# Second attention of a two-layer vision tower: five tiles in work at once, weighted sums in two chains, gathers in another order

## The chip, the core and the metric

One core of a Trainium2 chip runs the whole kernel. The time is that of the device, in microseconds (us), median of several runs. The engines are TensorE (PE, with its weight loads PEld), VectorE (DVE), ScalarE (ACT), GpSimd (POOL) and SyncE (SP), which here only issues transfers.

## The reference

Sixteen images of 49 tokens, 256 wide, pass through two layers. The change touches the join between them and the attention of the second:

```python
h = _L0_tok_ref(x, ...)
h = h + _L0_attn_ref(_layernorm(h), ...)
h = h + _L0_ffn_ref(_layernorm(h), ...)      # 32 experts, 8 for each token
h = h + _L1_attn_ref(_layernorm(h), ...)
h = h + _L1_ffn_ref(_layernorm(h), ...)      # 8 experts and a shared one
...
def _L1_attn_ref(x, wq, bq, wk, bk, wv, bv, wo, bo, gamma, beta):
    Q, K, V = x @ wq + bq, x @ wk + bk, x @ wv + bv
    Q, K, V = (y.reshape(B * H, S, D) for y in (Q, K, V))     # a plain reshape
    attn = softmax(einsum('bqd,bkd->bqk', Q, K) / sqrt(D))
    ctx = einsum('bqk,bkd->bqd', attn, V).reshape(B, S, E)
    out = ctx @ wo + bo + x
    return (out - mean(out)) * rsqrt(var(out) + 1e-5) * gamma + beta
```

## The kernel before

The tokens are 8 tiles (TILES) of two images, with 64 of the 128 partitions for each; H holds the running stream. Each engine has a program of its own, and semaphores join them. In VectorE's program steps.do is an instruction followed by a wait for its own end; steps.mark is the instruction without the wait.

The first layer's expert part ends with the results of every expert in device memory (DRAM). POOL gathers, for each tile and each of the 8 ranks k, the rows of the tokens (L1367, gather_rank); rank k can be gathered once expert 31 - k is stored. gather_early gathers tiles 0 to 2, gather the rest, into three buffers. VectorE's combine (L928) adds the eight gathered rows, each with its weight, to H, one after the other.

The second attention then goes per tile through these links:

- statistics of the stream (L937, L939), root on ScalarE (L1238), normed rows N (L945, L946), turned by TensorE (L1659), copied by ScalarE (L1242), multiplied with wqkv1 (project_rows, L1458), bias added by VectorE (add_qkv_bias, L954);
- since the reference reshapes plainly, a head's rows are another cut of the flat array: SP stores q, k and v to DRAM (L554) and loads queries and keys (L568, four transfers) and values (L577, four) in the new cut;
- TensorE turns queries and keys (L1675), VectorE masks key pairs (L961), ScalarE copies queries (L1246), TensorE makes the scores (L1458 with operands room and QK), VectorE takes the maximum (L968) and subtracts it (L969), ScalarE takes exponentials (L1250);
- TensorE turns the probabilities (L1697), ScalarE copies (L1254), TensorE attends (L1458, VB and PRT), VectorE scales (L976, L977), SP stores and loads once more (L583, L591);
- TensorE turns the results (L1714) and projects them with wo1; VectorE adds the residual (L983), takes statistics, finishes the stream (L991 to L994), takes statistics again and makes the final rows (L999, L1002); TensorE turns them (L1726) and makes the router's logits; ScalarE copies these (L1271), and POOL splits the rows into a high and a low part (L1397). L1123 is a table load of ScalarE asked for by hand (exponential or root).

The order of every engine is written out by hand as one loop over tiles, in which pass t works on tiles t (scores to scaling), t + 2 and t + 3 (sums, statistics, qkv) and t - 1, t - 2 (projection, final rows, router). The turn of queries and keys also waits for z_ready of an earlier tile, since it shares a buffer of PSUM with the projection. After the loop the router's choice is computed on VectorE and the last expert part runs.

## Time and profile before

| | us |
|---|---|
| median of 3 runs | 559.66 (559.58 to 560.79) |
| profiled execution, its time | 563.59 |
| its span, first to last instruction | 561.8 |
| busy in the span: PE, DVE, ACT, POOL | 406.5, 365.4, 251.9, 243.6 |
| first weighted sum of the second layer's input | 284.2 |
| last router logits copied | 470.8 |

The page's mean granted TensorE clock is 0.83 of full speed. The stage that the change touches lies between the last two rows. A row of a timeline gives the start, the duration, engine, line of the kernel, operation, output and inputs, how many instructions are merged, and in brackets how long the engine was idle before it and what released it. A matmul in f32 is recorded as two.

### The profile page before, as it was taken

To read this page: it belongs to the slowest core of one execution; us is meant where nothing else is said; L and a number is where in the kernel's file an instruction comes from. 1 tells how busy PE (TensorE), PEld (TensorE's weight loads), DVE (VectorE), ACT (ScalarE), POOL (GpSimd) and SP (SyncE) were. 2 spreads that over 40 slices of the span, in tenths; PEclk is the share of its full clock that TensorE was granted. 3 is DMA by queue.
4 is the path that set the end of the run, shared out by engine and by line. 5 is a ranking of instruction groups with operands and counts; after the bars stand their busy time and mean duration, and the time that the engine had idled before them with its cause. 6 is when DMAs were issued, how large, how long until landed. Compare 5 with 4: busy or idle time off the path is not lost.

```text
span 561.8 us, 9849 instructions
## 1 busy us (share of the span) xinstructions
PE 406.5 (72%) x3221; PEld 353.3 (63%) x3221; DVE 365.4 (65%) x841; ACT 251.9 (45%) x491; POOL 243.6 (43%) x243
## 2 busy tenths in 40 slices
PE   5899989865279999999915554663763456679991
PEld 4778877644179999999902233432443335679991
DVE  5667777664689999999945666556654425444442
ACT  1245555444348888888700242524334435122220
POOL 0104666655534544455678872474301005234410
PEclk9999999785579999999967677756766765889997
DMA  8995111111358999999663685545424111133201
GB/s 291 407 400 198 66 60 58 57 51 59 98 164 278 303 313 316 320 321 316 220 187 100 121 127 79 111 82 88 96 41 55 16 14 57 59 97 115 102 0 57
DMA packets 102238, 82.85 MB, mean 147 GB/s; under 512 B 69406, under 2 KB 74942, under 8 KB 102078
## 3 DMA queue, kind: packets, MB, share of 16 engines
q1 hardware_dynamic: 96062, 69.58, 42.4%
q0 software_dynamic: 6144, 12.87, 7.5%
q8 instruction: 17, 0.28, 0.2%
q14 instruction: 15, 0.12, 0.1%
HBM read 56.40 MB, written 29.94 MB: 154 GB/s over the span
## 4 chain that ended last, share of the span: by engine, by line
PE 50%; DVE 18%; DMA 10%; issue 7%; POOL 5%; ACT 4%; SPq 4%; DVEq 0%; POOLq 0%; ACTq 0%
PE psum L1458 38%; PE psum L1777 4%; DVE H L928 3%; POOL room L1367 2%; POOL spare L1367 2%; PE psum L1600 2%; DMA qkv_flat<-work 2%; SPq L568 2%; DMA ctx_flat<-CX 1%; PE psum L1506 1%; SPq L577 1%; DMA room<-comb_flat 1%; PE psum L1469 1%; DMA room<-expert_results,used_slots 1%; DMA y_rows<-ctx_flat 1%
## 5 line engine op out<-in xcount | busy, mean ns | idle before, releaser
L1458 PE MATMUL psum<-N_high,w_high 128*128 128x256 f32 (+1 forms) x264 | 84.4, 320 | 4.1 <-DVE N_low L873 3.0
L1341 POOL DMA_INDIRECT expert_rows<-row,slots x64 | 63.4, 991 | 50.1 <-issue 27.3
L1348 POOL TENSOR_TENSOR w_low<-gu_w,w_high 128x768 fp32r<-128x768 f32 x30 | 55.6, 1853 | 61.9 <-ACT w_high L1165 61.9
L1458 PE MATMUL psum<-N_low,w_high 128*128 128x256 f32 (+1 forms) x264 | 81.5, 309 | 0.0
L1458 PE MATMUL psum<-N_high,w_low 128*128 128x256 f32 (+1 forms) x264 | 80.8, 306 | 0.0
L1367 POOL DMA_INDIRECT spare<-expert_results,used_slots x48 | 50.4, 1050 | 13.9 <-issue 13.3
L1458 PEld LDWEIGHTS psum<-N_high,w_high 128*128 128x128 f32 x264 | 52.5, 199 | 4.4 <-issue 4.4
L1458 PEld LDWEIGHTS psum<-N_low,w_high 128*128 128x128 f32 x264 | 52.6, 199 | 0.0
L1458 PEld LDWEIGHTS psum<-N_high,w_low 128*128 128x128 f32 x264 | 52.5, 199 | 0.0
L1123 ACT ACT_TABLE_LOAD x35 | 44.9, 1283 | 9.2 <-DMA tok_b<-in_tok_b 8.6
L1458 PE MATMUL psum<-wqkv,NT 128*128 128x512 f32 (+1 forms) x64 | 35.8, 723 | 0.9 <-ACT NT L1242 0.9
L1458 PE MATMUL psum<-dn_high,hid_high 128*128 128x256 f32 x128 | 35.2, 286 | 1.6 <-DVE dn_low L886 1.6
L1458 PE MATMUL psum<-dn_low,hid_high 128*128 128x256 f32 x128 | 34.8, 282 | 0.0
L1458 PEld LDWEIGHTS psum<-NT,spare 128*128 128x128 f32 x256 | 30.6, 197 | 1.4 <-ACT NT L1134 0.7
L928 DVE SCALAR_TENSOR_TENSOR H<-spare,weights,H 128x256 f32<-128x256 f32 x48 | 23.3, 485 | 12.3 <-DMA spare<-expert_results,used_slots 10.9
L1458 PE MATMUL psum<-NT,spare 128*128 128x98 f32 x256 | 30.7, 277 | 0.5 <-ACT NT L1134 0.5
L1458 PEld LDWEIGHTS psum<-wqkv,NT 128*128 128x128 f32 x64 | 17.1, 281 | 18.4 <-issue 16.1
L1165 ACT CAST w_high<-gu_w 128x768 fp32r<-128x768 f32 x32 | 26.6, 834 | 3.7 <-DMA gu_w<-in_gu_w 2.6
L1458 PE MATMUL psum<-room,QK 32*64 32x98 f32 x256 | 7.7, 378 | 27.5 <-ACT QK L1246 27.5
L1406 POOL CAST w_high<-gu_w 128x512 fp32r<-128x512 f32 (+1 forms) x18 | 9.4, 523 | 40.4 <-PE psum L1777 30.9
L1600 PE MATMUL psum<-const,xrows 128*128 128x128 f32 x128 | 20.2, 282 | 9.0 <-DMA xrows<-expert_rows 9.0
L1389 POOL TENSOR_TENSOR residual<-N,bo 128x256 f32<-128x256 f32 x8 | 6.0, 748 | 47.0 <-DVEq L985 47.0
(217 smaller groups left out, 1077.4 us busy)
## 6 DMA issues: line engine op xcount, KB each, us to landing
gu_w<-in_gu_w SPq DMA_DIRECT2D x32, 384.0 KB, 4.2
expert_rows<-zeros SPq DMA_DIRECT2D x2, 4096.0 KB, 23.1
dn_w<-in_dn_w SPq DMA_DIRECT2D x32, 256.0 KB, 3.4
xrows<-expert_rows SPq DMA_DIRECT2D x32, 256.0 KB, 3.7
expert_results<-y_rows SPq DMA_DIRECT2D x32, 256.0 KB, 3.6
gu_w<-in_w SPq DMA_DIRECT2D x9, 384.0 KB, 3.1
room<-comb_flat SPq DMA_DIRECT2D x4, 784.0 KB, 5.7
qkv_flat<-work SPq DMA_DIRECT2D x8, 384.0 KB, 2.7
```

Of the source, the lines that this page charges most:

```text
L568: sp.dma_start(QK_rows[t % 2][SLOT * im:SLOT * im + SLOT, n, :].rearrange("q (h d) -> q h d", d=HD), head_rows(t, im, n)).then_inc(qk_load ...
L928: ins = nc.vector.scalar_tensor_tensor(stream, gathered_rows[t % 3][:, k, :], weights[:, t, k:k + 1], stream, ALU.mult, ALU.add)
L1123: nc.scalar.activation(table_of[:, n:n + 1], cols("eps"), function)
L1165: nc.scalar.copy(gu_high[u][:], gu_w[u][:].rearrange("p k n -> p (k n)")).then_inc(gu_high_ready, 1)
L1341: pool.indirect_dma_start(table, bass.IndirectOffsetOnAxis(ap=slots[:, t, k:k + 1], axis=0), row[t % 2][:], None, bounds_check=E0 * ROWS - ...
L1348: nc.gpsimd.tensor_tensor(gu_low[u][:], gu_w[u][:].rearrange("p k n -> p (k n)"), gu_high[u][:].bitcast(F32), ALU.subtract).then_inc(gu_lo ...
L1367: pool.indirect_dma_start(gathered_rows[t % 3][:, k, :], None, results[0:rows, :], bass.IndirectOffsetOnAxis(ap=used_slots[:, t, k:k + 1], ...
L1389: nc.gpsimd.tensor_tensor(residual[t % 3][:], N[t % 2][:], bo1[:], ALU.add)
L1406: nc.gpsimd.tensor_copy(high, w1[u][:, lo:hi]).then_inc(high_step, 1)
L1458: mm = nc.tensor.matmul(dst, a, b, start=(n == 0), stop=(n == len(terms) - 1))
L1600: mm = nc.tensor.transpose(bank(u, 0)[:, f * CAP + c * P:f * CAP + (c + 1) * P], xrows[u][:, c, f * P:(f + 1) * P], cols("ident"))
L1777: mm = nc.tensor.matmul(psum[:, 4 + at // 2, (at % 2) * D:(at % 2 + 1) * D], a, b, start=False, stop=True, skip_group_check=True)
```

## The change

The work on each tile stays what it is, but for these: the eight weighted sums become two alternating chains (even ranks into the stream, odd ranks into the gathered row of rank 7) and one more addition; the two statistics of a pass follow each other without a wait between; the matmul for queries and keys together is split in one for queries and one for keys, with the scores between. The prologue is gone, and one loop over passes gives every engine links of up to five tiles: t (sums to qkv), t - 1 (queries and keys to shifted scores), t - 2 (exponentials to scaled heads), t - 3 (projection to final rows), t - 4 (router). SP stores qkv last in a pass and loads queries, keys and values first in the next. POOL takes the early gathers in the order in which experts end, zeroes the hidden buffers late, and splits the first two weight sets after the rows of tiles 4 and 5. TensorE's, VectorE's and ScalarE's old loops, which stand in the listing above, are removed.

```diff
@@ -591,18 +594,15 @@
-            for t in range(2):
-                store_qkv(t)
-                load_queries_and_keys(t)
-                load_values(t)
-            for t in range(TILES):
-                if t + 2 < TILES:
-                    store_qkv(t + 2)
-                    load_queries_and_keys(t + 2)
-                move_results(t)
-                if t + 2 < TILES:
-                    load_values(t + 2)
-                load_results(t)
+            for t in range(TILES + 2):
+                if among(t - 1):
+                    load_queries_and_keys(t - 1)
+                    load_values(t - 1)
+                if among(t - 2):
+                    move_results(t - 2)
+                    load_results(t - 2)
+                if among(t):
+                    store_qkv(t)
...
@@ -920,21 +920,31 @@
             def combine(t):
 
                 stream = H[:, t, :]
+                rows = [gathered_rows[t % 3][:, k, :] for k in range(TOP0)]
+                other = rows[TOP0 - 1]
                 if t > 0:
                     ve.wait_ge(gathered[t % 3], 16 * TOP0 * (t // 3 + (1 if t % 3 else 0)))
                 for k in reversed(range(TOP0)):
                     if t == 0:
                         ve.wait_ge(rank_moved[k], 32)
-                    ins = nc.vector.scalar_tensor_tensor(stream, gathered_rows[t % 3][:, k, :], weights[:, t, k:k + 1],
-                                                         stream, ALU.mult, ALU.add)
-                    if k > 0:
-                        steps.do(ins)
-                steps.do(ins)
+                    w = weights[:, t, k:k + 1]
+                    if k == TOP0 - 1:
+                        ins = nc.vector.tensor_scalar(other, rows[k], w, None, ALU.mult)
+                    else:
+                        total = other if k % 2 else stream
+                        ins = nc.vector.scalar_tensor_tensor(total, rows[k], w, total, ALU.mult, ALU.add)
+                    steps.mark(ins)
+                    if k < TOP0 - 1 and k > 0:
+                        steps.wait_but_newest()
+                steps.wait()
+                steps.do(nc.vector.tensor_tensor(stream, stream, other, ALU.add))
                 ve.sem_inc(combined, 1)
 
...
@@ VectorE
+            for t in range(TILES + 3):
+                if among(t):
+                    combine(t)
+                if among(t - 3):
+                    add_residual(t - 3)
+                if among(t):
+                    row_stats(H[:, t, :], stats_n)
+                if among(t - 3):
+                    row_stats(Z[(t - 3) % 2][:], stats_z)
+                if among(t):
+                    (steps.wait_but_newest if among(t - 3) else steps.wait)()
+                    moments_of(stats_n, moments_n, var_n)
+                if among(t - 3):
+                    steps.wait()
+                    moments_of(stats_z, moments_z, var_z)
+                    scale_residual(t - 3)
+                if among(t):
+                    new_rows(t)
+                if among(t - 3):
+                    finish_stream(t - 3)
+                if among(t - 2):
+                    scale_heads(t - 2)
+                if among(t - 3):
+                    steps.wait()
+                    row_stats(H[:, t - 3, :], stats_h)
+                if among(t - 1):
+                    key_pairs(t - 1)
+                if among(t - 3):
+                    steps.wait()
+                    moments_of(stats_h, moments_h, var_h)
+                if among(t - 1):
+                    largest_scores1(t - 1)
+                if among(t - 3):
+                    final_rows(t - 3)
+                if among(t - 1):
+                    shift_scores(t - 1)
+                if among(t):
+                    add_qkv_bias(t)
...
@@ ScalarE
+            for t in range(TILES + 4):
+                if among(t - 2):
+                    exponentials1(t - 2)
                     load_table(ACT.Sqrt)
+                if among(t - 3):
+                    copy_results(t - 3)
+                if among(t - 2):
+                    copy_probs1(t - 2)
+                if among(t - 4):
+                    copy_final_rows(t - 4)
+                    high_final_rows(t - 4)
+                if among(t):
+                    root_of(t, var_n, moments_n, dev_n, root_n)
+                if among(t - 3):
+                    root_of(t - 3, var_z, moments_z, dev_z, root_z)
+                if among(t):
+                    copy_rows(t)
+                if among(t - 1):
+                    copy_queries(t - 1)
+                if among(t - 3):
+                    root_of(t - 3, var_h, moments_h, dev_h, root_h)
+                if among(t - 1):
                     load_table(ACT.Exp)
...
@@ GpSimd
+            for k in (7, 6, 5, 4, 3):
                 gather_early(0, k)
+            for k in (2, 1, 0):
+                gather_early(1, k + 5)
+                gather_early(0, k)
+            for k in reversed(range(5)):
                 gather_early(1, k)
             for k in reversed(range(TOP0)):
                 gather_early(2, k)
             pool.wait_ge(late_loaded, 16 * len(late))
+            for t in range(TILES + 4):
+                if among(t + 3):
+                    gather(t + 3)
+                if among(t):
+                    residual_rows(t)
+                if among(t - 4):
+                    split_rows(t - 4)
+                if t == TILES - 4:
+                    for x in hid1_high + hid1_low:
+                        ins = nc.gpsimd.tensor_copy(x[:].rearrange("p t i q -> p (t i q)"), zeros[:, 0:HT * P])
+                    ins.then_inc(pool_setup, 1)
+                if among(t - TILES) and t < TILES + 2:
                     split_weights(t - TILES, 0, t - TILES, False)
...
@@ TensorE
-            def project_rows(t):
+            def project_queries(t):
-                product(psum[:, 0, 0:2 * D], [(NT[t % 2][:, f, :], wqkv1[:, f, 0:2 * D]) for f in range(KD)])
+                product(psum[:, 0, 0:D], [(NT[t % 2][:, f, :], wqkv1[:, f, 0:D]) for f in range(KD)])
+
+            def project_keys_and_values(t):
+                product(psum[:, 0, D:2 * D], [(NT[t % 2][:, f, :], wqkv1[:, f, D:2 * D]) for f in range(KD)])
...
+            for t in range(TILES + 4):
+                if among(t - 2):
+                    turn_probs1(t - 2)
+                if among(t - 3):
+                    turn_results(t - 3)
+                if among(t - 4):
+                    turn_final_rows(t - 4)
+                if among(t - 3):
+                    project_results(t - 3)
+                if among(t - 4):
+                    route(t - 4)
+                if among(t - 2):
+                    attend(t - 2)
+                if among(t):
+                    turn_rows1(t)
+                if among(t - 1):
+                    turn_queries_and_keys(t - 1)
+                if among(t):
+                    project_queries(t)
+                if among(t - 1):
+                    score_pairs(t - 1)
+                if among(t):
+                    project_keys_and_values(t)
```

**SP, one steady pass.** qkv_flat<-work is the store of q, k, v, work<-qkv_flat the loads of queries and keys, VB those of values, ctx_flat<-CX the store of results, y_rows their load. Before:

```order
L554 DMA qkv_flat<-work 128x3x256
L568 DMA work<-qkv_flat 64x16x16 x4
L583 DMA ctx_flat<-CX 49x16x16 x2
L577 DMA VB<-qkv_flat 64x8x16 x4
L591 DMA y_rows<-ctx_flat 49x256 x2
```

After:

```order
L557 DMA qkv_flat<-work 128x3x256
L571 DMA work<-qkv_flat 64x16x16 x4
L580 DMA VB<-qkv_flat 64x8x16 x4
L586 DMA ctx_flat<-CX 49x16x16 x2
L594 DMA y_rows<-ctx_flat 49x256 x2
```

The loads of values now stand directly behind those of queries and keys, and the store and load of results behind both; the pass begins with the loads of the tile whose store ended the pass before.

**TensorE, one steady pass.** const is the identity of a turn: N are the new rows, work queries and keys, y_rows results, PR probabilities, row the final rows; room,QK are scores, VB,PRT the attended values. Before:

```order
L1659 MATMUL psum<-const,N 128x128 x2
L1458 MATMUL psum<-room,QK 64x98 x16
L1458 MATMUL psum<-wqkv,NT 128x512 x2
L1458 MATMUL psum<-wqkv,NT 128x256 x2
L1714 MATMUL psum<-const,y_rows 128x128 x2
L1697 MATMUL psum<-const,PR 128x128 x8
L1458 MATMUL psum<-wo,CXT 128x256 x2
L1726 MATMUL psum<-const,row 128x128 x2
L1458 MATMUL psum<-VB,PRT 64x34 x16
L1458 MATMUL psum<-router_w,CXT 128x8 x2
L1675 MATMUL psum<-const,work 128x128 x4
```

After:

```order
L1722 MATMUL psum<-const,PR 128x128 x8
L1739 MATMUL psum<-const,y_rows 128x128 x2
L1751 MATMUL psum<-const,row 128x128 x2
L1480 MATMUL psum<-wo,CXT 128x256 x2
L1480 MATMUL psum<-router_w,CXT 128x8 x2
L1480 MATMUL psum<-VB,PRT 64x34 x16
L1681 MATMUL psum<-const,N 128x128 x2
L1700 MATMUL psum<-const,work 128x128 x4
L1480 MATMUL psum<-wqkv,NT 128x256 x2
L1480 MATMUL psum<-room,QK 64x98 x16
L1480 MATMUL psum<-wqkv,NT 128x256 x4
```

A pass now starts with the probabilities, results and final rows of older tiles, and the scores stand between queries and the rest of qkv.

**VectorE, from the new rows N to the shifted scores.** Before:

```order
L945 RECIPROCAL rstd_n<-dev_n 128x1
L946 TENSOR_SCALAR N<-H,moments_n,rstd_n 128x256
L976 RECIPROCAL rden<-psum 128x16
L977 TENSOR_TENSOR CX<-psum,rden 128x256
L991 SCALAR_TENSOR_TENSOR Z<-Z,moments_z,gamma 128x256
L993 RECIPROCAL rstd_z<-dev_z 128x1
L994 SCALAR_TENSOR_TENSOR H<-Z,rstd_z,H 128x256
L937 BN_STATS stats_h<-H 128x6
L939 BN_AGGR moments_h<-stats_h 128x2
L999 RECIPROCAL rstd_h<-dev_h 128x1
L1002 TENSOR_SCALAR row<-H,moments_h,rstd_h 128x256
L961 TENSOR_TENSOR room<-psum,const 128x392
```

After:

```order
L956 TENSOR_SCALAR N<-H,moments_n,rstd_n 128x256
L1012 RECIPROCAL rstd_z<-dev_z 128x1
L1013 SCALAR_TENSOR_TENSOR H<-Z,rstd_z,H 128x256
L993 RECIPROCAL rden<-psum 128x16
L994 TENSOR_TENSOR CX<-psum,rden 128x256
L945 BN_STATS stats_h<-H 128x6
L971 TENSOR_TENSOR room<-psum,const 128x392
L949 BN_AGGR moments_h<-stats_h 128x2
L981 TENSOR_REDUCE top<-psum 128x16
L1017 RECIPROCAL rstd_h<-dev_h 128x1
L1020 TENSOR_SCALAR row<-H,moments_h,rstd_h 128x256
L986 TENSOR_TENSOR room<-psum,top 128x784
```

The key pairs (room<-psum,const) and the maximum (top) now stand before the final rows (rstd_h, row), and the shift after them.

## Rows read from the trace of the kernel before

**Rows 1.** Timeline of 398 to 420 us, one pass; columns as described above.

```profile
398.47 0.96 DVE L954 TENSOR_TENSOR work<-psum,bqkv 128x768 f32<-128x768 f32 x1 [2.92 <-PE psum L1458]
...
399.45 0.38 SPq L554 DMA_DIRECT2D qkv_flat<-work  x1
...
402.03 2.73 SPq L568 DMA_DIRECT2D work<-qkv_flat  x4
...
406.19 1.09 PE L1675 MATMUL psum<-const,work 128*128 128x128 f32 x4 [3.90 <-DVEq L985]
...
410.73 1.28 ACT L1123 ACT_TABLE_LOAD   x1
...
412.54 0.96 PE L1458 MATMUL psum<-room,QK 32*64 32x98 f32 x32 [4.05 <-ACT QK L1246]
...
413.44 5.25 PE L1458 MATMUL psum<-wqkv,NT 128*128 128x512 f32 x8
...
413.61 0.97 DVE L968 TENSOR_REDUCE top<-psum 128x16 f32<-128x784 f32 x1 [1.77 <-PE psum L1458]
...
414.62 0.97 DVE L969 TENSOR_TENSOR room<-psum,top 128x784 f32<-128x784 f32 x1
...
418.73 0.96 DVE L954 TENSOR_TENSOR work<-psum,bqkv 128x768 f32<-128x768 f32 x1 [3.14 <-PE psum L1458]
```

**Rows 2.** Waits of 324 to 420 us: total, times, longest.

```profile
PE psum L1458 <- ACT QK L1246: 17.0, 5, 4.4
```

**Rows 3.** Timeline: first loads and their turn, qkv and turns elsewhere.

```profile
307.91 2.86 SPq L568 DMA_DIRECT2D work<-qkv_flat  x4
...
313.18 1.12 PE L1675 MATMUL psum<-const,work 128*128 128x128 f32 x4 [4.22 <-DMA work<-qkv_flat]
...
305.24 0.41 PE L1659 MATMUL psum<-const,N 128*128 128x128 f32 x2 [1.69 <-DVE work L954]
...
306.11 2.85 PE L1458 MATMUL psum<-wqkv,NT 128*128 128x512 f32 x8 [0.46 <-ACT NT L1242]
...
347.45 0.66 PE L1675 MATMUL psum<-const,work 128*128 128x128 f32 x4
```

**Rows 4.** Timeline, VectorE: two independent operations; the eight sums of a tile.

```profile
315.50 0.41 DVE L946 TENSOR_SCALAR N<-H,moments_n,rstd_n 128x256 f32<-128x256 f32 x1
...
315.83 0.95 DVE L954 TENSOR_TENSOR work<-psum,bqkv 128x768 f32<-128x768 f32 x1
...
380.47 4.13 DVE L928 SCALAR_TENSOR_TENSOR H<-spare,weights,H 128x256 f32<-128x256 f32 x8 [1.28 <-DMA spare<-expert_results,used_slots]
```

**Rows 5.** Timeline: start of the stage, and its tail.

```profile
292.68 0.99 POOL L1367 DMA_INDIRECT spare<-expert_results,used_slots  x1 [0.30 <-issue]
...
295.47 0.48 DVE L928 SCALAR_TENSOR_TENSOR H<-spare,weights,H 128x256 f32<-128x256 f32 x1 [2.92 <-DMA spare<-expert_results,used_slots]
...
299.20 4.35 PE L1458 MATMUL psum<-wqkv,NT 128*128 128x512 f32 x8 [0.46 <-ACT NT L1242]
...
445.75 0.97 DVE L969 TENSOR_TENSOR room<-psum,top 128x784 f32<-128x784 f32 x1
...
453.95 0.99 SPq L583 DMA_DIRECT2D ctx_flat<-CX  x2
...
457.80 0.62 SPq L591 DMA_DIRECT2D y_rows<-ctx_flat  x2
...
470.62 0.17 ACT L1271 COPY logits<-psum 128x8 f32<-128x8 f32 x1 [0.63 <-PE psum L1458]
```

**Rows 6.** Stretches: us, PE, PEld, DVE, ACT, POOL busy, PEclk, DMA share; landings of qkv_flat.

```profile
362.00:366.00 4.00, 0.25 (x3) 0.16 (x2) 3.38 (x8) 1.95 (x4) 0.00 (x0) 0.71 0.62 58
...
380.00:390.00 10.00, 3.81 (x45) 2.67 (x43) 8.22 (x21) 3.39 (x9) 3.39 (x6) 0.71 0.46 72
390.00:400.00 10.00, 7.50 (x53) 4.86 (x54) 4.16 (x8) 4.00 (x8) 6.91 (x7) 0.61 0.53 109
...
DMA to landing us min/median/max: 2.6/3.0/4.5
```

More of the change, by code:

```diff
@@ L110, in wait, with wait_but_newest @@
         self.eng.wait_ge(self.sem, self.base + self.n)
+    def wait_but_newest(self):
+        self.eng.wait_ge(self.sem, self.base + self.n - 1)
 def vit_tower(nc, dram, out):
@@ L927, in combine, with row_stats, moments_of @@
                         ve.wait_ge(rank_moved[k], 32)
-                    ins = nc.vector.scalar_tensor_tensor(stream, gathered_rows[t % 3][:, k, :], weights[:, t, k:k + 1],
-                                                         stream, ALU.mult, ALU.add)
-                    if k > 0:
-                        steps.do(ins)
-                steps.do(ins)
+                    w = weights[:, t, k:k + 1]
[9 more added lines that the diff above has]
+                steps.do(nc.vector.tensor_tensor(stream, stream, other, ALU.add))
                 ve.sem_inc(combined, 1)
-            def moments_of(src, stats, moments, ready):
+            def row_stats(src, stats):
                 ve.sem_inc(passed, 1)
-                steps.do(nc.vector.bn_stats(stats[:], src))
+                steps.mark(nc.vector.bn_stats(stats[:], src))
+            def moments_of(stats, moments, ready):
                 ve.sem_inc(passed, 1)
@@ L961, in key_pairs, with score1_views, largest_scores1, shift_scores @@
                 nc.vector.tensor_tensor(KB1[t % 2], keys, mask, ALU.mult).then_inc(kb1_ready, 1)
-            def shift_scores(t):
-                ve.wait_ge(scored1, t + 1)
+            def score1_views(t):
                 sc = psum[:, 4:8, 0:4 * S].rearrange("p r (m k) -> p r m k", k=S)
                 sm = SM[t % 2][:].rearrange("p (r m) k -> p r m k", r=4)
-                mx = top[t % 2][:].rearrange("p (r m) -> p r m", r=4)
-                steps.do(nc.vector.tensor_reduce(mx, sc, AX.X, ALU.max))
+                return sc, sm, top[t % 2][:].rearrange("p (r m) -> p r m", r=4)
+            def largest_scores1(t):
+                ve.wait_ge(scored1, t + 1)
+                sc, sm, mx = score1_views(t)
+                steps.mark(nc.vector.tensor_reduce(mx, sc, AX.X, ALU.max))
+            def shift_scores(t):
+                sc, sm, mx = score1_views(t)
+                steps.wait()
                 nc.vector.tensor_tensor(sm, sc, repeat(mx, S), ALU.subtract).then_inc(shifted1, 1)
@@ L1003, in final_rows @@
                                         ).then_inc(n3_ready, 1)
[L1005 to L1031 removed]
+            for t in range(TILES + 3):
[26 more added lines that the diff above has]
+                if among(t - 3):
+                    steps.wait()
+                    moments_of(stats_h, moments_h, var_h)
[7 more added lines that the diff above has]
+                    add_qkv_bias(t)
@@ L1433, in _ @@
             pool.wait_ge(late_loaded, 16 * len(late))
-            for x in hid1_high + hid1_low:
-                ins = nc.gpsimd.tensor_copy(x[:].rearrange("p t i q -> p (t i q)"), zeros[:, 0:HT * P])
-            ins.then_inc(pool_setup, 1)
-            residual_rows(0)
-            gather(3)
-            residual_rows(1)
-            for t in range(TILES + 2):
-                if t + 2 < TILES:
-                    residual_rows(t + 2)
-                if t >= 2:
-                    split_rows(t - 2)
-                if t + 4 < TILES:
-                    gather(t + 4)
-                if t >= TILES:
+            for t in range(TILES + 4):
[10 more added lines that the diff above has]
+                if among(t - TILES) and t < TILES + 2:
                     split_weights(t - TILES, 0, t - TILES, False)
```

94 lines of the change are left out of this document (6 added, 88 removed).

## Prediction

> **What bounds the kernel now.** I read the rows around one repetition first, then the waits, then the clock. One pass of the second attention takes 20.3 us: the bias addition L954 runs at 398.47 and again at 418.73 [rows 1]. Follow what leads from one to the other. DVE goes on to the eight weighted sums of another tile (4.13 us [rows 4]) and only then adds the residual; TensorE stood behind that (z_ready) and turns queries and keys at 406.19. ScalarE waits for DVE's last statistics, loads the table of exponentials (1.28 us, 410.73) and only then copies the queries; the scores run at 412.54, the maximum at 413.61, the shift at 414.62, and the matmuls of a later tile's qkv, begun behind the scores, take 5.25 us and end the pass [rows 1]. The transfers are not in this: a tile stored at 399.45 and loaded from 402.03 on is turned two passes later [rows 1]. The waits say the same: from 324 to 420 us TensorE waits 17.0 us in five places for the query copy [rows 2]. No engine is full: in the 20 us from 380 to 400 TensorE is busy 3.81 + 7.50 = 11.3, DVE 8.22 + 4.16 = 12.4, POOL 3.39 + 6.91 = 10.3 [rows 6]. So a pass is a chain with waits on each side, and its price is latency.
>
> **Part 1, the pass order (PE, DVE, ACT, SP).** A tile now has its links in five passes, and every engine starts a pass with what an earlier pass made ready. I take the time b at which the bias addition of tile t-1 starts, and ask when that of tile t can start. The store issues at b + 0.98 (398.47 to 399.45), the first load 2.58 later (402.03) [rows 1]. From first load to the turn that waited for it alone are 5.27 us (307.91 to 313.18) [rows 3]. Turning tile t-1 can thus begin at b + 8.83: the trip through DRAM, hidden before by two passes, comes onto the chain, while sums, residual and table load leave it. No order within a pass shortens it. What follows in the new order:
> - At TensorE's high clock: turn 0.66 [rows 3]; queries of tile t, a third of the 1536 columns that take 2.85, so 0.95 [rows 3]; scores start at b + 10.45, the maximum 1.07 later, at 11.52; then the small reciprocal and the final rows now stand before the shift, which costs 0.5 over the 1.01 between maximum and shift, shift at 13.07, 0.9 to the bias: **14.0 us**. Keys and values (1.9) end at 13.3 and are hidden.
> - At the low clock: turn 1.09, queries a third of 5.0 (1.67), scores at b + 11.6 to 12.55, then keys and values 3.3, so bias at **15.9 us**. The cover of keys and values is gone there.
> What else must fit before b + 8.83? Exponentials (0.9), transposes of probabilities, projection, router and attended values together take about 5 us high and 7.7 low (an estimate: part of the 11.3 us of TensorE [rows 6] and the copies between them), new rows then end about b + 7.0 to 7.8 and are turned before 8.5. DVE: 12.4 us of work before [rows 6], 1 us less with part 2, against a pass of 14: off the chain, with 2 to 3 us to spare. SP: its own round is 0.4 + 2.58 + 2.7 (queries and keys [rows 1]) + about as much for the four value loads + 3.85 from moving results to loading them (453.95 to 457.80 [rows 5]) + 0.7 = 13.0 us, under 14.0 but close. The results issued last land in 2 to 3 us, about when TensorE wants them.
>
> Which clock? In [rows 6] the stretch 362 to 366 has a mean of 0.71 with TensorE busy only in its first 0.25 us, so it fell about 1.5 us after its last matmul; a gap of 1.69 (idle before 305.24 [rows 3]) was survived. The new pass has two gaps of about 1.5 us before the turns. That is on the edge, so I take three passes of five at 14.0 and two at 15.9: **14.8 us** a pass.
>
> **Part 2, weighted sums in two chains.** Eight waiting sums take 4.13 us, 0.516 each; two operations that don't depend on each other start 0.33 apart (315.50 and 315.83) [rows 4]. Two alternating chains cost 8 x 0.33 + 0.2 + 0.52 = 3.4 us against 4.4 with its gap. The ends are -1.0 us if both chains overlap and +0.5 if nothing does and the ninth operation is simply added; I take the first, which is the nearest row. Either way the sums end before b + 5 and the tile's new rows before b + 8.8: in a pass this is worth nothing. In the first pass its last addition costs 0.5. Statistics in pairs likewise save about 0.3 us a pass off the chain.
> Here the Trainium skill speaks against the change: VectorE: DVE Perf Modes, section The DRAIN you can't avoid, has every operation start only when the pipe is empty, with the same total for eight copies with and without a semaphore after each. By it the sums cost 0.5 us more a tile instead of 1.0 less and the total is later by 0.5 (first pass only); the row at 315.83, which starts before the 0.41 us of 315.50 are over, disagrees with it.
>
> **Part 3, gathers in the order experts end.** All 24 early gathers run back to back on POOL, 1.3 us each; the fourteenth, of rank 0 of tile 0, runs at 292.68 [rows 5], so the last at about 306. The order changes nothing of that total, but that one moves to the eleventh place, to about 289.4 with half a microsecond of waiting for experts that end later. Its sum then ends 295.95 - 2.7 = 293.3, and the first qkv, 299.20 + 4.35 = 303.55 before, ends at 300.9 [rows 5]. Setting hidden buffers to zero (four casts of POOL) moves behind the gather of tile 7, where POOL has slack: 0. POOL's pass is eight gathers of 1.3 and some 2.3 of small work, 12.8, and its gathers are one or two passes ahead: hidden.
>
> **The sum.** Tile 0: bias 301.0, store 302.0, loads 304.8, turn 310.1, scores 312.9 (low clock), bias of tile 1 at 316.5. The second pass starts cold, 15.0: 331.5. Five passes to the bias of tile 7: 331.5 + 5P. Then the drain: turn + 8.8, scores + 10.2, shift of tile 7 ended + 13.8; before, from that point (445.75 + 0.97 = 446.72) to the last logits (470.62 + 0.17 = 470.79) are 24.1 us [rows 5]; the new order sets router and projection before the attended values, and these wait for copies behind a table load, + 2: 26. The last logits come at 371.3 + 5P. With P = 14.8: 445.3, against 470.79: **-25.5 us**. Of these the five passes and the second give most, the start 3. What comes after hangs on the last logits by the same wait and keeps its 91.0 us (561.8 - 470.8); the splits of the first two weight sets move ahead of it, but TensorE waited for rows there, not for them: 0.
> Profiled execution: 563.59 (span 561.8), so about 538.1 there (span 536.3). The median of the three runs is 559.66, 3.9 under the profiled one; the same gain gives **534.2 us**.
>
> **The rivals.**
> 1. *Transfers slow down.* The same small-packet loads come every 14.8 instead of 20 us. The engines' share was 0.46 and 0.53 from 380 to 400 and landings of these loads lie between 2.6 and 4.5 us, median 3.0 [rows 6]. Value loads now follow straight behind those of queries and keys, and the store of results behind both. If the 5.27 grow by 1 to 3 us, P is 16 to 18 and the gain 19.5 to 9.5: 540.2 to 550.2. For it: shares will be about 0.7. Against it: the 5.27 were measured with value loads and gathers in flight. The Trainium skill, DMA: Bandwidth & Descriptors, section Latency and other measured facts, has the access latency of HBM at 0.2 us on average and 2 us at high load; that is this rival's direction, and by its 1.8 us twice in the chain (store, load) P would be 18.4, an estimate, and the time 552.
> 2. *The clock stays high throughout* and hand-offs are as tight as in the rows: P 14.0 or a little less (13.4 if landings shorten after the last gather): gain 29.5 to 32.5, 527.2 to 530.2.
> 3. *The clock never rises*: P 15.9, gain 20: 539.7. Against it, each pass has some 5 us of TensorE work in a row, and in the rows the clock rises within that.
> 4. *Slower than before.* SP is one queue: in it the loads of results wait for the store of results, and the next tile's store stands behind both. If that store lands behind the value loads' packets, every pass is SP's round of 13.0 plus the excess. It decides from P = 19.9 (371.3 + 5P = 470.8), an excess of 6.9 us over the usual 2.9 us wait; at 9 us it gives 22 and the time is 570. In the tail, with no value loads between, the wait was 3.85 from issue to issue, and no landing row is near 9 us.
> 5. *The change does not do what it says*: the two chains gain nothing because each operation waits anyway. Worth 0 to 0.5 us, since they are off the chain.
>
> **How the numbers follow.** Forecast (P 14.3 to 15.6, 531 to 538.5): 0.45. Rival 1: 0.22. Rival 2: 0.16. Rival 3: 0.12. Rival 4: 0.03; the rest, 0.02, is no difference. Low end 526 covers rival 2 and a further 1 us in the start; high end 547 covers rival 3 and most of rival 1. Faster by over 0.2% (about 1.1 us, what a measurement of this kernel can tell from no change): 0.95; within: 0.02; slower: 0.03.
>
> **What would show it.** Bias additions of neighbouring tiles 14 to 16 us apart. TensorE's turn of queries and keys waits for a load, not for z_ready, in most passes; if not, the chain is another. Scores start about 1.6 to 2.8 us after that turn. TensorE's turn at 0.66 us means the high clock there, 1.1 the low. Weighted sums start 0.33 us apart; the first qkv ends near 301. The stretch from the last logits to the end stays 91 us. I am wrong if the wait ahead of the turn exceeds 5.3 us after the first load, if SP is never idle in a pass, or if DVE waits for nothing.

## The result

| | before | after |
|---|---|---|
| median of four runs | 560.14 us (559.58 to 560.79) | 546.50 us (546.31 to 546.68) |
| span of the profiled execution | 561.8 | 544.8 |
| PE, DVE, ACT, POOL busy | 406.5, 365.4, 251.9, 243.6 | 404.5, 363.7, 250.0, 242.6 |
| last router logits copied | 470.79 | 457.97 |
| from there to the end | 91.0 | 86.8 |

The ratio is 0.9756, 95% interval 0.9739 to 0.9773: faster by 2.4%, 13.6 us. The forecast was 534.2 with a range of 526 to 547. The time lies at the slow end of it, 0.5 us inside, in the territory of the first rival (540.2 to 550.2). No engine works much less than before; what fell is waiting.

One pass of the kernel after, from the timeline (it answers to [rows 1]):

```profile
336.38 0.96 DVE L964 TENSOR_TENSOR work<-psum,bqkv 128x768 f32<-128x768 f32 x1 [0.45 <-PE psum L1480]
337.37 0.39 SPq L557 DMA_DIRECT2D qkv_flat<-work  x1
340.11 3.01 SPq L571 DMA_DIRECT2D work<-qkv_flat  x4
346.42 1.12 PE L1700 MATMUL psum<-const,work 128*128 128x128 f32 x4 [1.92 <-DMA work<-qkv_flat]
349.17 0.96 PE L1480 MATMUL psum<-room,QK 32*64 32x98 f32 x32
350.06 2.98 PE L1480 MATMUL psum<-wqkv,NT 128*128 128x256 f32 x8
350.23 0.97 DVE L981 TENSOR_REDUCE top<-psum 128x16 f32<-128x784 f32 x1 [2.01 <-PE psum L1480]
351.64 0.97 DVE L986 TENSOR_TENSOR room<-psum,top 128x784 f32<-128x784 f32 x1
353.07 0.96 DVE L964 TENSOR_TENSOR work<-psum,bqkv 128x768 f32<-128x768 f32 x1 [0.47 <-PE psum L1480]
```

The chain is the one forecast. The tile stored at 337.37 is loaded from 340.11 on and turned in the same pass, by a TensorE that waits for the load. TensorE waits nowhere for the residual's sum any more. What the pass takes is another matter: 16.69 us here. The eight bias additions L964 start at 301.26, 318.81, 336.38, 353.07, 367.71, 385.50, 401.32 and 417.73, so the five passes from the third to the eighth take 81.35 us, 16.27 each, where 14.8 was forecast and the same five additions took 95.3 before. From the waits over the whole span, and from the view of qkv_flat:

```profile
PE psum L1700 <- DMA work<-qkv_flat: 16.4, 6, 4.0
```

```profile
DMA to landing us min/median/max: 2.2/3.1/4.5
```

TensorE waited for these loads in six turns of eight, up to 4.0 us. From the first load to the turn the eight tiles take 6.76, 7.02, 6.31, 5.22, 7.93, 6.05, 6.01 and 5.24 us. Ahead of the turns at 5.22 and 7.93 TensorE waited not for loads but for the new rows N, 3.25 and 5.50 us: VectorE's path to N is a close second to the trip. Landings are hardly longer than before (2.6/3.0/4.5 in [rows 6]).

The stretches show the clock (columns as in [rows 6]; of the turns, seven of eight take 1.06 to 1.12 us, the low level, and only one 0.69):

```profile
320.00:330.00 10.00, 1.82 (x34) 1.30 (x34) 5.12 (x15) 1.83 (x5) 7.84 (x9) 0.74 0.81 142
330.00:340.00 10.00, 8.90 (x72) 6.54 (x72) 6.13 (x12) 5.39 (x8) 8.01 (x9) 0.75 0.63 134
390.00:400.00 10.00, 6.74 (x79) 4.96 (x79) 6.09 (x17) 3.24 (x8) 2.24 (x4) 0.66 0.56 51
400.00:410.00 10.00, 6.05 (x60) 4.48 (x59) 9.32 (x23) 5.34 (x12) 1.15 (x2) 1.00 0.44 78
```

The granted clock is 1.00 from 400 to 410 us, yet the turn at 410.88, behind a wait of 1.62, takes 1.12 again: in this kernel the clock rises in the work after a turn and falls in the wait before the next. The longest pass, 17.79 us, has this in it (timeline, VectorE and GpSimd):

```profile
368.84 0.95 DVE L935 SCALAR_TENSOR_TENSOR H<-room,weights,H 128x256 f32<-128x256 f32 x1
369.38 0.99 POOL L1416 TENSOR_TENSOR residual<-N,bo 128x256 f32<-128x256 f32 x1
...
370.34 0.91 POOL L1417 TENSOR_TENSOR H<-H,beta 128x256 f32<-128x256 f32 x1
...
371.21 0.87 POOL L1424 TENSOR_TENSOR N_low<-CXT,N_high 128x98 fp32r<-128x98 f32 x2
371.45 2.57 DVE L935 SCALAR_TENSOR_TENSOR room<-room,weights 128x256 f32<-128x256 f32 x1
...
372.03 1.16 POOL L1467 CAST hid_high<-zeros 128x512 fp32r<-128x512 f32 x2
373.14 1.35 POOL L1467 CAST hid_low<-zeros 128x512 fp32r<-128x512 f32 x2
...
375.09 0.47 DVE L935 SCALAR_TENSOR_TENSOR H<-room,weights,H 128x256 f32<-128x256 f32 x1
...
378.62 0.41 DVE L956 TENSOR_SCALAR N<-H,moments_n,rstd_n 128x256 f32<-128x256 f32 x1
...
379.08 0.69 PE L1681 MATMUL psum<-const,N 128*128 128x128 f32 x2 [5.50 <-DVE N L956]
...
379.56 1.06 PE L1700 MATMUL psum<-const,work 128*128 128x128 f32 x4
```

Weighted sums that take 0.47 us elsewhere take 0.94 to 0.95, and one 2.57, while GpSimd works without a gap from 369.38 to 374.5. The new rows come at 378.62 and the turn, which had only them to wait for, at 379.56.

### The profile page after: what moved, and what is told of

Its sections match the earlier page's. It is cut to its first block, busy times and chain, and to the rows that moved or that the text cites. A ratio compares the mean times of both kernels' runs of the same rounds, so it can differ in the third digit from the quotient of the medians.

```text
span 544.8 us, 9913 instructions
## 1 busy us (share of the span) xinstructions
PE 404.5 (74%) x3253; PEld 357.4 (66%) x3253; DVE 363.7 (67%) x849; ACT 250.0 (46%) x491; POOL 242.6 (45%) x243
## 4 chain that ended last, share of the span: by engine, by line
PE 49%; DVE 23%; DMA 13%; issue 6%; SPq 3%; ACT 3%; DVEq 0%; POOL 0%; POOLq 0%; ACTq 0%
PE psum L1480 36%; DMA work<-qkv_flat 4%; PE psum L1801 4%; DMA qkv_flat<-work 3%; SPq L571 2%; DVE y_rows L868 2%; PE psum L1622 2%; PE psum L1700 2%; PE psum L1528 1%; DMA gate_w<-in_gate_w 1%; DVE work L964 1%; DVE N_low L873 1%; PE psum L1491 1%; DVE work L860 1%; DVE H L935 1%
## 5 line engine op out<-in xcount | busy, mean ns | idle before, releaser
L1480 PE MATMUL psum<-N_high,w_high 128*128 128x256 f32 (+1 forms) x264 | 83.3, 315 | 3.3 <-DVE N_low L873 2.2
L1394 POOL DMA_INDIRECT spare<-expert_results,used_slots x48 | 49.2, 1024 | 19.0 <-issue 12.5
L1480 PEld LDWEIGHTS psum<-N_low,w_high 128*128 128x128 f32 x264 | 51.5, 195 | 0.0
L1480 PE MATMUL psum<-wqkv,NT 128*128 128x256 f32 x96 | 37.5, 551 | 0.5 <-ACT NT L1271 0.5
L1681 PE MATMUL psum<-const,N 128*128 128x128 f32 x16 | 4.7, 390 | 37.2 <-DVE N L956 37.2
L1480 PEld LDWEIGHTS psum<-wqkv,NT 128*128 128x128 f32 x96 | 25.9, 288 | 6.9 <-issue 1.4
L1681 PEld LDWEIGHTS psum<-const,N 128*128 128x128 f32 x16 | 2.0, 178 | 38.6 <-DVE N L956 26.5
L1433 POOL CAST w_high<-gu_w 128x512 fp32r<-128x512 f32 (+1 forms) x18 | 9.5, 528 | 39.8 <-PE psum L1801 26.6
L1238 ACT CAST hid_high<-work 128x512 fp32r<-128x512 f32 x32 | 19.9, 622 | 15.2 <-DVE work L860 15.0
```

The lines of the kernel that those rows point to most:

```text
L1238: nc.scalar.copy(hid_high[u], hid[u]).then_inc(hid_high_ready, 1)
L1394: pool.indirect_dma_start(gathered_rows[t % 3][:, k, :], None, results[0:rows, :], bass.IndirectOffsetOnAxis(ap=used_slots[:, t, k:k + 1], ...
L1480: mm = nc.tensor.matmul(dst, a, b, start=(n == 0), stop=(n == len(terms) - 1))
```

## The experiments

Each was timed beside the kernel before, on four chips in all. There the kernel before took 562.1 to 562.6 us, about 2 more than in the result above, and runs of one kernel lay up to 11.5 us apart. The kernel after was not timed beside them, so totals that an expectation sets against 546.5 are better compared by the ratio, and even that roughly: "values behind" has the passes of the kernel after and yet an interval wholly below the change's. Differences between variants are therefore read from the traces, one profiled execution each. "Five passes" is the time from the third bias addition to the eighth: 95.3 before, 81.35 after. In three variants with nearly the pass of the kernel after it is 81.16, 81.27 and 81.59, which shows how much of it is scatter.

**Two chains alone**, on the kernel before:

```diff
+                    steps.mark(ins)
+                    if k < TOP0 - 1 and k > 0:
+                        steps.wait_but_newest()
+                steps.wait()
+                steps.do(nc.vector.tensor_tensor(stream, stream, other, ALU.add))
```

> The kernel before with the weighted sums in two chains and nothing else. If sums start 0.39 apart instead of 0.516 and stand on the old pass's chain (bias, sums, residual, z_ready, turn), five passes and the start get about 0.7 us shorter each: 554 to 556.5 against 560.1 for before. If the operations do not overlap (the rule of the pipe that must be empty), the ninth operation adds 0.5 a tile: 563 to 564. If the sums are off the old chain: 560.

Measured: 561.64 us, ratio 0.999 (0.995 to 1.0031), no change; five passes 92.42, 0.58 less for each, in the fastest of its executions (556.71); TensorE still waits up to 3.84 us for VectorE's residual ahead of the turn.

**One chain again**, on the kernel after (the same lines taken out):

> The changed kernel with the old single chain of sums. Theory (the new pass is bound by the trip through DRAM): sums are off the chain, 546.5 to 548 against 546.5. Rival (VectorE's own work bounds the new pass): 1 us a pass for seven passes, 552 to 554.

Measured: 543.55 us, ratio 0.9675 (0.9624 to 0.9727); five passes 83.23, 0.38 more for each; last logits 457.38, no later than the 457.97 of the kernel after. VectorE's own work does not bound the pass, which would have given 552 to 554. The two chains save VectorE some time, but the end of the stage does not feel it.

**Gather order alone**, on the kernel before:

```diff
-            for t in range(2):
-                for k in (7, 6, 5, 4):
-                    gather_early(t, k)
...
+            for k in (7, 6, 5, 4, 3):
                 gather_early(0, k)
```

> The kernel before with the early gathers in the order in which experts end and nothing else. Theory: the first tile's sums end 2.7 us earlier, but the third tile still needs all 24 gathers, which end no earlier: 559.5 to 561 against 560.1. Rival (the start of the first tile sets the stage): 557.4.

Measured: 563.99 us, ratio 1.0036 (0.9996 to 1.0075), no change. Tile 0's rows are ready 3.4 us sooner (L946 at 294.11, 297.52 before), yet its bias addition starts at 303.94 instead of 304.14: in the old order it stands behind the eight sums of tile 1, which end at 302.05, and their statistics. Alone the gather order is worth nothing; what it is worth under the new pass order was not run.

**Splits of the first weight sets late**, on the kernel after:

```diff
-                if among(t - TILES) and t < TILES + 2:
-                    split_weights(t - TILES, 0, t - TILES, False)
+                if t >= TILES + 2:
+                    split_weights(t - TILES - 2, 0, t - TILES - 2, False)
```

> The changed kernel with the first two weight splits of GpSimd back behind the last two tiles' rows, as before. Theory: GpSimd's splits beside the router's small VectorE operations stretched these before (one of 0.2 took 1.2 us, twice), so the stage after the last logits gets longer again: 548.5 to 550.5 against 546.5, with such long operations in its trace. Rival (the stage's length has nothing to do with them): 546.5.

Measured: 548.10 us, ratio 0.9765 (0.9696 to 0.9835), five passes 81.27; the stretch behind the last logits 87.9, against 86.8. Early splits explain 1 us at most of the 4.2 by which that stretch shrank. The kernels with the chains or the gathers alone, which split late too, have 86.9 and 90.1 there, and the variants that split early 85.3 to 89.3. So the early splits are not shown to be worth anything, and most of the 4.2 is not the change's.

**Values behind**, on the kernel after: the value loads follow the store of results, instead of the loads of queries and keys.

```diff
                     load_queries_and_keys(t - 1)
-                    load_values(t - 1)
                 if among(t - 2):
                     move_results(t - 2)
+                if among(t - 1):
+                    load_values(t - 1)
```

> The changed kernel with SP issuing the value loads behind the store of results instead of straight behind the loads of queries and keys. Theory (the value loads in the same rings lengthen the trip: 6.0 to 6.3 us from first load to turn instead of 5.27): trip 5.3, 0.7 us a pass, 541 to 543. Rival (the trip is the four issues of queries and keys and their landing, whatever follows): 546 to 547. Since the move of results waits for scaled heads, values may come late: then 548 or more.

Measured: 546.06 us, ratio 0.9678 (0.9626 to 0.9731); five passes 81.59; from the first load to the turn 7.03, 6.73, 6.19, 5.64 for the first four tiles, where the kernel after has 6.76, 7.02, 6.31, 5.22. Value loads in flight do not lengthen the trip.

**Values first**, on the kernel after: the four value loads ahead of those of queries and keys.

> The changed kernel with the value loads ahead of those of queries and keys: these start 2.7 us later. Theory (trip on the chain of every pass): 2 to 2.7 us for each of seven passes, less where a pass waited for new rows, 561 to 565. Rival (trip not on the chain): under 549.

Measured: 567.13 us, more than expected, ratio 1.0066 (1.0032 to 1.01); five passes 94.57, 2.64 more for each, about the time of four issues (2.73). The first load starts 6.26 to 6.75 after the bias addition instead of 3.55 to 3.92. On the mean the delay put into the trip comes out of the pass nearly one for one: the trip is the chain. Pass by pass it does not: the one that the new rows had held loses nothing (17.43 instead of 17.79), and the others 2.3 to 5.7.

**TensorE kept busy**, on the kernel after. The added products write a bank that nobody reads then:

```diff
+            def stay_busy(t, n):
+                pe.wait_ge(qkv_ready, t)
+                for _ in range(n):
+                    nc.tensor.matmul(psum[:, 0, 0:112], cols("ident"), zeros[:, 0:112], start=True, stop=True)
...
+                if among(t) and t > 0:
+                    stay_busy(t, 10)
                 if among(t):
                     turn_rows1(t)
                 if among(t - 1):
+                    stay_busy(min(t, TILES), 6)
                     turn_queries_and_keys(t - 1)
```

> The changed kernel with 10 and 6 extra 128x112 matmuls of TensorE in its two idle gaps of each pass, into a free bank. Theory (half of the missed time is the low clock at turn, queries and scores: 1.1 instead of 0.66 and 1.9 instead of about 1.0): the turns run at 0.66, a pass loses about 1.3 us, 537 to 540. Rival (the trip alone decides and the clock is hidden by VectorE): 546.5; if the extra work delays the turns: over 548.

Measured: 546.15 us, not the 537 to 540 of the theory, ratio 0.9688 (0.9631 to 0.9745); passes 17.39, 15.22, 15.90, 21.09, 14.89, 13.86, 14.14, so five of them 79.88. Six turns of eight at 0.60 to 0.66. The one bad pass eats the gain, and its timeline shows why:

```profile
367.34 0.75 POOL L1416 TENSOR_TENSOR residual<-N,bo 128x256 f32<-128x256 f32 x1
...
368.02 3.19 DVE L1020 TENSOR_SCALAR row<-H,moments_h,rstd_h 128x256 f32<-128x256 f32 x1
...
369.35 1.16 POOL L1467 CAST hid_high<-zeros 128x512 fp32r<-128x512 f32 x2
370.46 1.22 POOL L1467 CAST hid_low<-zeros 128x512 fp32r<-128x512 f32 x2
371.14 0.96 DVE L986 TENSOR_TENSOR room<-psum,top 128x784 f32<-128x784 f32 x1
```

An operation of 0.41 us elsewhere ends only with GpSimd's run, at 371.2.

**Casts early**, on the kernel after: the four zeroing casts ahead of the loop over the passes.

```diff
+            for x in hid1_high + hid1_low:
+                ins = nc.gpsimd.tensor_copy(x[:].rearrange("p t i q -> p (t i q)"), zeros[:, 0:HT * P])
+            ins.then_inc(pool_setup, 1)
             for t in range(TILES + 4):
```

> The changed kernel with the zeroing of the hidden buffers by GpSimd moved back ahead of the pass loop. Theory (GpSimd's tensor work and VectorE's sums stretch each other: eight sums took 7.4 instead of 3.4 us in that pass, whose turn waited for the new rows): that pass falls from 17.8 to about 16, total 544.5 to 545.5 against 546.5. Rival (the stretch is off the chain): 546.5; if the later gathers then come late: 547.5.

Measured: 544.48 us, ratio 0.965 (0.9601 to 0.97). The pass of 17.79 becomes 15.69, and no pass of the five is over 17.3; the five take 80.32, only 1.0 less, since three others are 0.6 to 0.7 longer and one 0.9 shorter. The casts cost 2.1 us in their pass here. With the casts in place that pass took 17.58 with one chain and 17.63 with the values behind, but 15.91 with the splits late, where GpSimd's run stretched two of the weighted sums and not five: the cost differs from one execution to the next.

**Casts early, and fillers of ten and twelve**:

> The zeroing casts stand ahead of the loop, and TensorE gets ten filler products ahead of the turn of a tile's rows and twelve ahead of the turn of the queries and keys. The fillers write a bank that nobody reads then. If clock and casts are the two causes and they add up: no pass over 18, turns of 0.60 to 0.69 in at least six of eight passes, passes of tiles 5 to 7 near 14.0, those with gathers beside them near 15.2, so bias addition 2 to 7 takes about 2 x 15.4 + 3 x 14.1 = 73, against 81.35 in the changed kernel, and the median lies 5 to 8 below the changed kernel's (ratio to the kernel before near 0.962). If the long pass was a one-off of the execution and not the casts: one pass over 18 again. If the clock does not matter (the passes of 14 without the filler's help): 80 as with the casts alone.

Measured: 540.83 us, ratio 0.9656 (0.96 to 0.9712), five passes 77.68 instead of 73, no long pass. Passes without gathers take 15.2, not 14.0: now the fillers set the pass. In six of eight turns TensorE waits for no load. On its timeline, ten fillers and then twelve:

```profile
385.62 2.48 PE L1678 MATMUL psum<-zeros,const 128*128 128x112 f32 x20
387.95 0.38 PE L1685 MATMUL psum<-const,N 128*128 128x128 f32 x2
388.17 2.83 PE L1678 MATMUL psum<-zeros,const 128*128 128x112 f32 x24
390.83 0.60 PE L1704 MATMUL psum<-const,work 128*128 128x128 f32 x4
```

**Gathers behind the trip**, on the kernel after:

```diff
-                if among(t + 3):
-                    gather(t + 3)
                 if among(t):
                     residual_rows(t)
+                if among(t + 3):
+                    pool.wait_ge(qk_loaded[t % 2], 64 * (t // 2 + 1))
+                    gather(t + 3)
```

> Only the order on GpSimd is changed: in each pass the sum of the residual stands first, then the eight gathers of the tile three ahead wait until the queries' and keys' loads of this tile have landed. If the gathers are what lengthens the trip through DRAM: from first load to turn 5.2 to 5.4 in all passes (5.8 to 7.0 in the changed kernel up to tile 5), passes of tiles 0 to 4 shorter by 0.8 to 1.5 each, the median lower by 4 to 6. If the gathers do not matter for the trip (other traffic, or the low clock of the issuing queue): trips stay at 6 to 7, and the median within 1 of the changed kernel's. If the gathers then come too late for the sums three passes on: waits of VectorE for gathered rows appear and the passes get longer.

Measured: 543.68 us, ratio 0.9666 (0.9616 to 0.9716), five passes 81.16, from the first load to the turn 6.41, 6.56, 5.81, 6.17, 5.66, 6.36, 6.00, 5.17. The shortening to 5.3 did not come: gathers are not what makes the trip 6 us. The kernel after says so too: its last gather is issued at 368.37, and the trips from 389.06 and 404.87 take 6.05 and 6.01. They may add a part in the first three tiles (6.41, 6.56 and 5.81 here, 6.76, 7.02 and 6.31 there), and the run does not clear the trips of them wholly, since the last one or two gathers still run into the next tile's loads. A single issue can be what is long; of the loads that start at 321.4 (durations least, median, most):

```profile
L571 SPq DMA_DIRECT2D work<-qkv_flat x4: 579/674/2032, 321.4 to 324.8; - x4
```

**All three**: casts early, fillers of ten and twelve, gathers behind.

> Casts ahead of the loop, fillers on TensorE, gathers behind the trip, together. If the three terms (clock, casts, gathers beside the trip) are independent: every pass 13.9 to 14.6, bias addition 2 to 7 about 70 to 72, last logits near 443 to 446, median 530 to 536 by the span less about 1.5. If the gathers have no part in it, the same as the kernel with casts and fillers alone, within 1.

Measured: 547.90 us, ratio 0.978 (0.9705 to 0.9855), five passes 82.32, one of them 20.16: worse than without the gathers' wait. Its timeline says why:

```profile
385.90 1.28 POOL L1394 DMA_INDIRECT spare<-expert_results,used_slots  x1 [0.30 <-issue]
387.48 0.99 POOL L1394 DMA_INDIRECT spare<-expert_results,used_slots  x1 [0.30 <-issue]
388.49 0.71 POOL L1424 TENSOR_TENSOR N_low<-CXT,N_high 128x98 fp32r<-128x98 f32 x2
...
389.29 0.37 ACT L1293 COPY CXT<-psum 128x256 f32<-128x256 f32 x1 [2.71 <-POOL N_low L1424]
...
389.71 0.61 PE L1480 MATMUL psum<-router_w,CXT 128*128 128x8 f32 x4 [1.93 <-ACT CXT L1293]
...
391.33 4.04 PE L1679 MATMUL psum<-zeros,const 128*128 128x112 f32 x20
```

The held-back gathers push GpSimd's later work back. ScalarE's copy waited for a split queued behind them, and with it the router and, in TensorE's order, all that follows; the ten fillers behind that wait took 4.04 us, against 2.48 elsewhere.

**Casts early, and fillers of ten and six**, the version to which the runs point:

> As the kernel with casts ahead of the loop and fillers of ten and twelve products, but with ten and six. There seven of eight turns began when the second fillers were done, 10.6 to 10.8 after the bias addition, with no wait for the loads. If those fillers had become the bound: with six the turn begins 9.4 to 10 after the bias addition, the passes without gathers are 13.9 to 14.2 long, those with gathers 14.5 to 15.5, bias addition 2 to 7 takes 72 to 74 (77.68 with twelve, 81.35 in the changed kernel), and the ratio to the kernel before is near 0.955. If the loads land no earlier than that: 76 to 78 as before, with the waits for the loads back. If the long pass of GpSimd's queue beside VectorE returns without the casts, one pass of 18 or more, and about 77 to 79.

Measured: 539.77 us beside 562.57, ratio 0.9567 (0.9514 to 0.9619), the fastest kernel of the study. Its interval lies below that of the change, 0.9739 to 0.9773, and, which says more, below those of one chain and of the values behind, which begin at 0.9624 and 0.9626. The five passes take 75.97, not 72 to 74: 15.08, 18.20, 14.97, 13.86, 13.86. The mean granted clock from 300 to 420 us is 0.92 (0.77 in the kernel after). In the pass of 18.20 the trip was slow: the tile was stored at 349.98 and its first load began 4.26 us later, where the other tiles of this run need 2.6 to 3.1, and the turn came at 361.64. The clock fell behind the wait:

```profile
361.64 0.66 PE L1704 MATMUL psum<-const,work 128*128 128x128 f32 x4 [2.19 <-DMA work<-qkv_flat]
...
363.10 0.96 PE L1479 MATMUL psum<-room,QK 32*64 32x98 f32 x32
363.99 3.18 PE L1479 MATMUL psum<-wqkv,NT 128*128 128x256 f32 x8
```

At the high clock, behind the turn at 391.65, the scores take 0.59 and the keys and values 1.99.

## Why the prediction held in direction and fell short in size

- **The new chain: right.** The store, the loads and the turn set most passes, and the values-first run shows it. The pass order was never run without the rest; that the gain is its own follows from the chains and the gathers, which give none alone, and from the kernel with one chain, which keeps it. In two of the five passes the new rows came last: the forecast had them turned before b + 8.5, and they were at b + 8.4 and 11.4. The drain took 40.24 us (39.8 forecast), the first sums ended at 292.67 (293.3) and the first qkv's bias addition began at 301.26 (301.0). The last agreement is partly luck, as this start lies between 300.65 and 304.84 in the variants with the same gathers.
- **Two chains: nearly right that a pass gains nothing** (0.38 us by the one-chain run). Eight sums and the addition run from 302.13 to 305.70 in the kernel after, 3.6 us, where 3.4 was forecast and eight dependent sums took 4.13 [rows 4]. Starts are 0.39 to 0.40 apart, not 0.33. The Trainium skill (VectorE: DVE Perf Modes, The DRAIN you can't avoid) has the next operation wait for an empty pipe, by which the added ninth operation would have made them slower; the same section adds that an operation which is not held starts earlier. These rows show the second: an operation of 0.48 us is followed after 0.40.
- **The mis-sized term: P, 14.8 forecast, 16.27 measured**, 7.35 us over five passes. From bias addition to turn I had 8.83; the five took 10.04, 8.77, 11.85, 9.61 and 9.56, mean 9.97, which is 5.7 us in all. From turn to bias I had 5.17 and 7.07, so 5.93 in the assumed mix; measured 6.30, 1.9 us in all. (The two make 7.55; 0.2 of it I had given away by rounding the mix of 14.76 up to 14.8.) Within the first part, 3.0 us belong to the one held pass: "where POOL has slack: 0" was wrong, the casts cost up to 2.1 us there, not by GpSimd's time but by what VectorE loses beside it. The rest is the trip itself, 6.0 to 6.3 us from first load to turn where I took 5.27 from one row. That row was a short one: the same first trip in the two other kernels of the old order, chains alone and gathers alone, took 6.69 and 6.82:

```profile
308.25 3.42 SPq L571 DMA_DIRECT2D work<-qkv_flat  x4
314.94 1.12 PE L1686 MATMUL psum<-const,work 128*128 128x128 f32 x4 [6.24 <-DMA work<-qkv_flat]
...
308.21 3.25 SPq L568 DMA_DIRECT2D work<-qkv_flat  x4
315.03 1.11 PE L1672 MATMUL psum<-const,work 128*128 128x128 f32 x4 [4.28 <-DMA work<-qkv_flat]
```

So the longer trip need not be the new order's doing, as the first rival had it: the old order has it too, hidden in most tiles. The argument against that rival was wrong as well: while the 5.27 ran, from 307.91 to 313.18, GpSimd issued no gather between 307.0 and 311.2. In the other two it issued none from 306.5 to 310.4, so this is not why the first was short. Value loads are shown not to be the cause, and gathers not to be most of it. Longer single issues and landings of 3.1 to 4.5 us are seen; what makes them long stays open.
- **The clock: the mix was wrong.** I took three high passes of five; one turn of the five was high. With the clock held up, the passes undisturbed by gathers take 13.86: the 14.0 of the high pass came out as a whole by two errors that cancel (bias to turn 9.47 instead of 8.83, turn to bias 391.65 to 396.04, 4.39 instead of 5.17). The forecast also took clock and trip as independent. In the kernel after they go together: each of the six turns that waited for a load (1.44 to 3.98 us) ran at the low level. The length of the wait alone does not decide it: with the fillers, turns and scores ran at the high level behind waits of 2.77 and 2.00, and a turn at the low one behind 1.82.
- **The first two passes: 17.55 and 17.57** instead of 15.5 and 15.0, 4.6 us more. First load to turn is 6.76 and 7.02 there, where the forecast had 5.3, and both turns are at the low clock.
- **The account.** 0.26 in the start, 4.62 in the first two passes, 7.35 in the five, 0.44 in the drain: 12.67 us, which takes the forecast 445.3 for the last logits to 457.97. Behind them 4.2 us came back that I had called unchanged; this stretch lies between 85.3 and 91.0 in all the kernels here, with 86.9 in one of the old pass order, and the 91.0 of before was the longest of them. That leaves the span 8.5 over the forecast 536.3. The 4.2 us are luck: no step of the forecast had them, and with the 91.0 kept the time would have been 550.7, outside the range. The profiled execution of before was 3.9 over its median and that of after is not (546.58 beside 546.50), hence the 12.3 between 534.2 and 546.5.
- **The rivals.** The first was the nearest in size: P of 16 to 18, trip longer by 1 us. The Trainium skill (DMA: Bandwidth & Descriptors, Latency and other measured facts) has the access latency of HBM at 0.2 us on average and 2 us at high load; the estimate from it, 1.8 us twice in the chain, gave P = 18.4. The trace shows a growth of about 1 us in the loads and at most 0.7 between store and first load, and the measurement decides. The third, clock low, was true of four turns of the five. The fourth did not occur: every store was issued 0.98 to 0.99 us after its bias addition, as before. Only the values-first run, at 18.9 a pass, came near its point of decision, and by another delay.

## What to carry to other kernels

Deepening a software pipeline moves the bound to the longest chain inside one pass, here a round trip through DRAM; price that trip from several rows and not from one, of this and of neighbouring kernels (5.27, 6.69 and 6.82 for the same trip here), and price the clock together with it, since a longer wait can also cost the clock behind it. Look for the second chain too: in two passes of five it was the new rows that came last. An engine with slack is no free place for work: ask which neighbour slows down while it runs, and put GpSimd's runs of tensor operations where VectorE is idle. Where TensorE's gaps are short, a few idle products of the right number can hold the clock; too many become the bound themselves (passes of 13.86 with six ahead of the turn, 15.2 with twelve).

## What the runs showed of the hardware that I had not expected

- A VectorE operation beside a gapless run of GpSimd tensor operations can be held until near the run's end: 3.19 us instead of 0.41, 2.57 instead of 0.47. Others in the same run take about double, 0.94 to 0.95 instead of 0.47.
- Issues of equal loads on one queue take 0.58 to 0.67 us as a rule and now and then 1.6 to 2.0, with no gather in flight as well.
- Two VectorE operations without a dependence start 0.40 us apart though each is recorded as 0.48.
